# The last 64 keys of two batches in one Value fill

**Trace summary.** How to read it: one execution, slowest core, us unless ns; L and a number is a source line. 1 busy time by engine, 2 the same in 40 slices (tenths; PEclk the granted TensorE clock), 3 DMA queues, 4 the chain that set the end, 5 groups by cost and what they waited for, 6 DMA issues and landing times.

```text
span 1892.5 us, 46247 instructions
## 1 busy us (share of the span) xinstructions
PE 1848.7 (98%) x20648; PEld 1348.5 (71%) x20648; DVE 1015.1 (54%) x2434; ACT 744.9 (39%) x1137; POOL 53.3 (3%) x44
## 2 busy tenths in 40 slices
PE   7999999999999999999999999999999999998998
PEld 6777777777777777777777777777777775555544
DVE  6454545454545454545455555555455545455875
ACT  4243434343434343434343434343434332334464
POOL 0000000000000000000000000000000002151000
PEclk9999999999999999999999999999999999998999
DMA  5010101020202020101010101010101004424000
GB/s 198 23 49 23 50 18 54 4 69 2 71 2 71 1 69 3 58 15 57 16 56 16 52 20 45 27 45 27 46 27 46 27 2 152 157 91 135 2 17 29
DMA packets 58373, 88.54 MB, mean 47 GB/s; under 512 B 19264, under 2 KB 35648, under 8 KB 56896
## 3 DMA queue, kind: packets, MB, share of 16 engines
q1 hardware_dynamic: 58176, 85.59, 14.1%
HBM read 81.39 MB, written 4.19 MB: 45 GB/s over the span
## 4 chain that ended last, share of the span: by engine, by line
PE 92%; DVE 3%; DMA 2%; issue 2%; ACT 2%; SPq 0%; DVEq 0%; ACTq 0%
PE PS L349 23%; PE PS L350 20%; PE PS L351 20%; PE PS L420 6%; PE PS L403 6%; PE PS L439 5%; PE PS L856 5%; PE PS L887 3%; PE PS L930 1%; DMA raw<-in_w_down 1%; DMA raw<-in_w_gate 1%; DMA c_raw<-in_ctx 0%; PE PS L922 0%; ACT prob L542 0%; ACT tern_gate L1064 0%
## 5 line engine op out<-in xcount | busy, mean ns | idle before, releaser
L349 PE MATMUL PS<-c_hi,wk_hi 128*128 128x512 f32 (+2 forms) x1024 | 374.5, 366 | 9.6 <-DVE c_lo L1576 9.6
L350 PE MATMUL PS<-c_lo,wk_hi 128*128 128x512 f32 (+2 forms) x1024 | 354.6, 346 | 0.3 <-issue 0.3
L351 PE MATMUL PS<-c_hi,wk_lo 128*128 128x512 f32 (+2 forms) x1024 | 351.4, 343 | 0.0
L349 PE MATMUL PS<-wv_hi,c_hi 128*128 128x512 f32 (+1 forms) x832 | 339.7, 408 | 0.6 <-DVE kT L502 0.6
L350 PE MATMUL PS<-wv_lo,c_hi 128*128 128x512 f32 (+1 forms) x832 | 330.1, 397 | 0.0
L351 PE MATMUL PS<-wv_hi,c_lo 128*128 128x512 f32 (+1 forms) x832 | 326.3, 392 | 0.0
L500 ACT ACTIVATE kT<-PS,bk_col 128x512 f32<-128x512 f32 (+2 forms) x176 | 111.4, 633 | 518.1 <-PE PS L351 518.1
L610 DVE CUSTOM_DVE_ANT_0 prob<-PS,nmask,nmax 128x402 f32<-128x402 f32 x384 | 221.2, 633 | 155.6 <-issue 155.6
L349 PEld LDWEIGHTS PS<-c_hi,wk_hi 128*128 128x128 f32 x1024 | 192.3, 188 | 113.8 <-issue 58.6
L542 ACT ACTIVATE prob<-prob,nmax 128x1608 f32<-128x1608 f32 x128 | 208.4, 1632 | 19.9 <-DVE nmax L610 19.9
L351 PEld LDWEIGHTS PS<-c_hi,wk_lo 128*128 128x128 f32 x1024 | 192.8, 188 | 23.2 <-issue 0.4
(11 more groups left out here) (176 smaller groups left out, 1756.1 us busy)
## 6 DMA issues: line engine op xcount, KB each, us to landing
c_raw<-in_ctx SPq DMA_DIRECT2D x31, 1024.0 KB, 5.4
c_raw<-in_ctx SPq DMA_DIRECT2D x16, 644.0 KB, 4.9
c_raw<-in_ctx SPq DMA_DIRECT2D x18, 512.0 KB, 4.1
raw<-in_w_gate SPq DMA_DIRECT2D x1, 4096.0 KB, 13.3
raw<-in_w_up SPq DMA_DIRECT2D x1, 4096.0 KB, 13.2
raw<-in_w_down SPq DMA_DIRECT2D x1, 4096.0 KB, 14.9
x_n<-in_x SPq DMA_DIRECT2D x1, 2048.0 KB, 15.6
x_res<-in_x SPq DMA_DIRECT2D x2, 1024.0 KB, 6.3
```

What stands on the lines that cost most here:

```text
L349: pe.matmul(psum, lh, rh, start=(i == 0), stop=False)
L350: pe.matmul(psum, lh, rl, start=False, stop=False)
L351: last = pe.matmul(psum, ll, rh, start=False, stop=(i == n - 1))
```

**Old kernel.**

| | before |
|---|---|
| time, median of 3 (lowest to highest) | 1889.01 us (1888.22 to 1891.98) |
| profiled execution, its time | 1894.31 us |
| profiled execution, its span | 1892.5 us |
| TensorE matmul busy | 1848.7 us, 98% of the span |
| VectorE busy | 1015.1 us, 54% |
| ScalarE busy | 744.9 us, 39% |
| TensorE on the chain that ended last | 92% |
| mean granted TensorE clock | 0.995 of full speed |

**Computes.**

```python
def _L0_xattn_ref(q, k, v, mask, w_q, b_q, w_k, b_k, w_v, b_v, w_o, b_o):
    # q: layernorm(x), 16 x 64 x 512; k = v = ctx_1024, 16 x 1601 x 512; 16 heads of 32
    query = split_heads(q @ w_q.T + b_q)
    key = split_heads(k @ w_k.T + b_k)
    value = split_heads(v @ w_v.T + b_v)
    scores = jnp.einsum('bhqd,bhkd->bhqk', query, key) / np.sqrt(D_K)
    scores = jnp.where(mask == 0, jnp.float32(-1000000000.0), scores)
    attn = jax.nn.softmax(scores, axis=-1)
    x = jnp.einsum('bhqk,bhkd->bhqd', attn, value)
    x = x.transpose(0, 2, 1, 3).reshape(B, S, D_MODEL)
    return x @ w_o.T + b_o
```

**Patch.** The 65 rows of a batch's last chunk are cut into 64 rows and one row. The 64 rows of two neighbouring batches are loaded side by side into a tile of 128 columns, split into high and low parts, and share one fill. That fill is made in the prelude (batches 0 and 1) and at the end of each odd batch b (batches b+1 and b+2); even batches leave fill 14 out. The upper 64 rows of the result, of the odd batch, are parked in `v_pair` and moved to `v_sb` by a transfer when the batch before has been weighed. Row 1600 of all 16 batches is loaded element by element in the prelude, computed in one more fill after the query fills, and one row of it per batch is moved to `v_sb` by a transfer.

```diff
+LAST = CH - 1
+PAIRED = S2 % P // S * S
+SHARED_FILL = 14
+def shared_fills_saved(b):
+    return (b + 1) // 2
...
-        x_hi = rest.put("x_hi", [P, RT, KC, P], F32R)
+        x_hi = Area(kT_at + 4 * HG * S2W, kT_end).put("x_hi", [P, RT, KC, P], F32R)
...
+        def shares(b):
+            return b % 2 == 1
...
+            elif i == LAST:
+                pe.wait_ge(pair_hi_ready, shared_fills_saved(b) + 1)
+                pe.wait_ge(pair_lo_ready, shared_fills_saved(b) + 1)
+                mm = split_products(pe, PS[:, bank, :], [
+                    (pair_hi[:, k, :], pair_lo[:, k, :], wv_hi[:, k, :], wv_lo[:, k, :]) for k in range(KC)])
...
-                        for phase, chunks in ((-1, EARLY_V[-2:]), (0, LATE_V[-2:])):
+                        for phase, chunks in ((-1, EARLY_V[-3:]), (0, LATE_V[-2:])):
...
+                        if not shares(b - 1):
+                            pe.wait_ge(pair_moved, 16 * ((b + 1) // 2))
+                        pe.wait_ge(end_there, 16 * (b + 1))
...
             for n in range(13 - 2 * s, NF[s]):
-                fill(n)
+                if (s, n) != (1, SHARED_FILL) or shares(b):
+                    fill(n)
...
+                if i == LAST:
+                    if not first:
+                        eng.wait_ge(pair_moved, 16 * ((b + 1) // 2))
+                    copy(eng_name, eng, v_sb[0:PAIRED, i, :], src[0:PAIRED, :])
+                    ins = copy(eng_name, eng, v_pair[P - PAIRED:P, :], src[P - PAIRED:P, :])
+                else:
+                    ins = copy(eng_name, eng, v_sb[:, i, :], src)
...
+        def split_pair(eng_name, eng, b):
+            n = shared_fills_saved(b) + 1
+            if eng_name == "act":
+                eng.wait_ge(pair_loaded, 32 * n)
+                eng.activation(pair_hi[:, :, :], pair_raw[:, :, :], ACT.Copy).then_inc(pair_hi_ready, 1)
+            else:
+                eng.wait_ge(pair_hi_ready, n)
+                eng.tensor_tensor(pair_lo[:, :, :], pair_raw[:, :, :], pair_hi[:, :, :].bitcast(F32),
+                                  ALU.subtract).then_inc(pair_lo_ready, 1)
...
+        def load_pair(sp, b):
+            for i in range(2):
+                sp.dma_start(pair_raw[:, :, i * PAIRED:(i + 1) * PAIRED],
+                             ctx[b + i, :, :, P * LAST:P * LAST + PAIRED]).then_inc(pair_loaded, 16)
+        def place_last_rows(sp, b):
+            if b % 2 == 1:
+                sp.dma_start(v_sb[0:PAIRED, LAST, :], v_pair[P - PAIRED:P, :]).then_inc(pair_moved, 16)
+            sp.dma_start(v_sb[PAIRED:PAIRED + 1, LAST, :], v_ends[b:b + 1, :]).then_inc(end_there, 16)
...
+            load_pair(sp, 0)
             sp.dma_start(x_n[:, :, :], x.rearrange("(t p) d -> p t d", p=P)).then_inc(x_loaded, 16)
...
+            sp.wait_ge(ends_padded, 1)
+            for k in range(KC):
+                sp.dma_start(ends_raw[:, k, 0:B], ctx[:, :, k, S2 - 1].rearrange("b p -> p b"),
+                             allow_slow_non_contiguous=True).then_inc(ends_loaded, 16)
+            sp.wait_ge(pre_emptied["act"], PRE_E["act"])
+            place_last_rows(sp, 0)
             for b in range(B - 1):
+                if shares(b):
+                    sp.wait_ge(filled, fill_count(b - 2, 1, SHARED_FILL))
+                    load_pair(sp, b + 1)
                 for j in TILE_ORDER:
                     sp.wait_ge(filled, fill_count(b, 0, TILE_LAST[j]))
                     load_tile(sp, b + 1, j)
+                sp.wait_ge(pv_done, per_batch(b, 2 * HG, 2 * HG + 1))
+                place_last_rows(sp, b + 1)
...
-            pool.memset(kT[:, :, S2P:S2W], 0.0)
+            pool.memset(ends_raw[:, :, B:P], 0.0).then_inc(ends_padded, 1)
             pool.memset(nmask[:, S2:S2W], PADDED).then_inc(pads_ready, 1)
             pool.wait_ge(pre_filled, len(PRE_FILLS))
+            pool.memset(kT[:, :, S2P:S2W], 0.0)
...
+            act.wait_ge(ends_loaded, 16 * KC)
+            act.activation(ends_hi[:, :, :], ends_raw[:, :, :], ACT.Copy).then_inc(ends_hi_ready, 1)
             xq(*PRE_FILLS[RT:])
...
+            mm = split_products(pe, PS[:, bank, :], [
+                (ends_hi[:, k, :], ends_lo[:, k, :], wv_hi[:, k, :], wv_lo[:, k, :]) for k in range(KC)])
+            mm.then_inc(pre_filled, 1)
```

More of the change, by code:

```diff
@@ L85 @@
 TILE_LAST = [max(n for n in range(NF[0]) if FILLS[0][n][1] == j) for j in range(TILES)]
+assert FILLS[1][SHARED_FILL][0] == "v" and FILLS[1][SHARED_FILL][2] == LAST and FILL_ENGINES[1][SHARED_FILL] == "act"
+assert PAIRED == S and S2 == P * LAST + PAIRED + 1
 NE = {e: ALL_ENGINES.count(e) for e in ("act", "dve")}
@@ L171, in build @@
         after_tiles = one.at
+        kT_at = one.at
         kT = one.put("kT", [P, G, S2W])
         v_sb = one.put("v_sb", [P, CH, D])
+        kT_end = one.at
         nmask = one.put("nmask", [P, S2W])
@@ L184, in build @@
         bk_col, bv_col, bq_col, bq_neg = (one.put(n, [P, G]) for n in ("bk_col", "bv_col", "bq_col", "bq_neg"))
+        pair_hi = one.put("pair_hi", [P, KC, P], F32R)
+        pair_at = one.at
+        pair_raw = one.put("pair_raw", [P, KC, P])
+        pair_lo = Area(pair_at).put("pair_lo", [P, KC, P], F32R)
+        v_pair, v_ends = one.put("v_pair", [P, D]), one.put("v_ends", [P, D])
         turns_at = one.at
@@ L200, in build @@
         rest = Area(after_turns)
-        x_hi = rest.put("x_hi", [P, RT, KC, P], F32R)
+        x_hi = Area(kT_at + 4 * HG * S2W, kT_end).put("x_hi", [P, RT, KC, P], F32R)
+        ends_hi = rest.put("ends_hi", [P, KC, P], F32R)
+        ends_at = rest.at
+        ends_raw = rest.put("ends_raw", [P, KC, P])
+        ends_lo = Area(ends_at).put("ends_lo", [P, KC, P], F32R)
         stat, mv = rest.put("stat", [P, RT, 6]), rest.put("mv", [P, RT, 2])
@@ L281, in build @@
         hi_ready, lo_ready = sem("hi_ready"), sem("lo_ready")
+        ends_loaded, ends_padded = sem("ends_loaded"), sem("ends_padded")
+        ends_hi_ready, ends_lo_ready = sem("ends_hi_ready"), sem("ends_lo_ready")
+        pair_loaded, pair_hi_ready, pair_lo_ready = sem("pair_loaded"), sem("pair_hi_ready"), sem("pair_lo_ready")
+        end_there, pair_moved = sem("end_there"), sem("pair_moved")
         filled = sem("filled")
@@ L300, in build @@
         OB = 3
-        PRE_FILLS = [("x", t, 0) for t in range(RT)] + [("q", g, h) for g in range(G) for h in range(2)]
+        PRE_FILLS = [("x", t, 0) for t in range(RT)] + [("q", g, h) for g in range(G) for h in range(2)] + [("ends", 0, 0)]
         pre_ring = Ring([0, 1, 2], ["dve" if f[0] == "x" or f[2] else "act" for f in PRE_FILLS])
@@ L312, in fill_count @@
         def fill_count(b, s, n):
-            return b * sum(NF) + (NF[1] + order_of(s, n) + 1)
+            return b * sum(NF) + (NF[1] + order_of(s, n) + 1) - shared_fills_saved(b)
         def emptied_at(b, o):
@@ L318, in emptied_at @@
             before = FILL_ENGINES[1].count(e)
-            return emptied[e], b * NE[e] + (before + sum(x == e for x in ALL_ENGINES[:o + 1]))
+            saved = shared_fills_saved(b) if e == "act" else 0
+            return emptied[e], b * NE[e] + (before + sum(x == e for x in ALL_ENGINES[:o + 1])) - saved
         def emptied_count(b, s, n):
             if s < 0:
-                e, rank = emptied_at(b, order_of(1, n))
-                return e, rank - NE[ALL_ENGINES[order_of(1, n)]]
+                return emptied_at(b - 1, order_of(1, n))
             return emptied_at(b, order_of(s, n))
@@ L335, in bank_emptied @@
                 return emptied_at(b, max(m for m in same if m < o))
-            e, value = emptied_at(b, same[-1])
-            return e, value - NE[ALL_ENGINES[same[-1]]]
+            if same[-1] == order_of(1, SHARED_FILL) and not shares(b - 1):
+                same.pop()
+            return emptied_at(b - 1, same[-1])
+        def shares(b):
+            return b % 2 == 1
         def per_batch(b, n, value):
@@ L430, in weigh @@
                     if s == 0:
-                        for phase, chunks in ((-1, EARLY_V[-2:]), (0, LATE_V[-2:])):
+                        for phase, chunks in ((-1, EARLY_V[-3:]), (0, LATE_V[-2:])):
                             for m in range(NF[phase]):
                                 if FILLS[phase][m][0] == "v" and FILLS[phase][m][2] in chunks:
-                                    pe.wait_ge(*emptied_count(b, phase, m))
+                                    if FILLS[phase][m][2] < LAST or shares(b - 1):
+                                        pe.wait_ge(*emptied_count(b, phase, m))
+                        if not shares(b - 1):
+                            pe.wait_ge(pair_moved, 16 * ((b + 1) // 2))
+                        pe.wait_ge(end_there, 16 * (b + 1))
                 g = HG * s + h
@@ L505, in empty_fill @@
                     eng.wait_ge(pv_done, per_batch(b, 2 * HG, 2 * HG * s + 1))
-                m = chunk_rows(i)
-                ins = copy(eng_name, eng, v_sb[0:m, i, :], src[0:m, :])
+                if i == LAST:
```

(26 more changed lines are left out.)

**Predicted.** TensorE, busy for 98% of the span, was taken to set the time: 1889.0 us, less 19.5 for seven fewer fills, plus 2 given back in the prelude, makes 1871.5 us, range 1867 to 1881.

**Outcome.** Faster: a run takes 1.0% less time than it did.

The changed kernel takes 1872.46 us (median of 4 runs, 1870.14 to 1876.16); the kernel before, run beside it, 1890.49 us (median of 4, 1888.22 to 1893.90). The ratio is 0.9899, with a 95% interval of 0.9884 to 0.9915: faster by 1.0%. The medians are 18.0 us apart; the ratio's interval stands for 16 to 22 us.

The account below looks back on a forecast made before the run.

Parts of the forecast that it names:

- A fill was priced by the distance of its starts: TensorE, end of a batch: a fill that goes saves 2.79 us; seven fewer save 19.5 us.
- 65 stationary columns cost as much as 128: Last chunk's matmuls on TensorE: a shared fill with 128 columns takes as long as one with 65, 2.79 us.
- No new wait within the batches: Added splits and second copy fall on ScalarE and VectorE, busy 39% and 54%: no new wait beyond tenths of a microsecond.
- The give-back in the prelude: Prelude: about 1 us for handover and start, plus 1 us taken for a row 1600 stall; 2 in the sum.
- a longer handover from the last prelude fill to the first scores: End of prelude: the 1.1 us wait also takes in GpSimd's key padding; with the start, about 1 us.
- the start: Start of the kernel: the pair's load and split come in; together with the handover, about 1 us.
- a stall for row 1600: Prelude: pieces land near 65 us, TensorE can run until about 63; some 3 us possible, 1 us taken.
- The small pieces: Row 1600's load in the prelude: 8192 four-byte pieces at 73 ns each take 37 us over 16 engines.
- the rival in which the pieces hold TensorE for 114 us: Prelude: pieces on four DMA engines take 149 us, land near 177 us; kernel some 1985 us; chance of slower 0.04.

**Why the prediction was right.**

The forecast was 1871.5 us, between 1867 and 1881; measured were 1872.46 us. Against the kernel that ran beside it, 17.5 us of gain were forecast and 18.0 measured.

**The cause of the gain.** In each of the eight even batches TensorE no longer does twelve matmuls, and it had no other reason to wait there. Their second phases became 2.77 us shorter each, 22.1 us in all; the prelude gave 3.6 us back, which leaves 18.5 us. With the old matmuls put back on TensorE alone, and everything else of the change kept, the kernel took 1894.7 us beside 1891.9 for the kernel before: the whole gain was gone, so it was TensorE's time. With the shared fill in seven odd batches cut from twelve matmuls to one, it took 1854.9 us, 17.6 us less than the changed kernel; the eleven starts that fall away are 2.57 us in each fill, 18.0 us in seven.

**A fill was priced by the distance of its starts.** The profile gives one matmul 0.39 to 0.42 us; twelve by that price would be 4.8 us, and seven fills 34 us, nearly twice what came. The prediction took 2.79 us, from the start of a fill to the start of the work behind it, and the phases then showed 2.77. Matmuls overlap, so a row's mean duration must not be multiplied by its count.

**65 stationary columns cost as much as 128.** That was read from the starts and held: 2.55 us from the first to the last of twelve matmuls with 65, 2.57 with 128. The smaller weight load is shorter in the profile of the kernel before (between the bars: us in all, mean ns of one), but it runs beside the matmul before it.

```profile
L349 PEld LDWEIGHTS PS<-wv_hi,c_hi 128*128 128x128 f32 x768 | 144.1, 188 | 38.6 <-DVE kT L502 0.9
L349 PEld LDWEIGHTS PS<-wv_hi,c_hi 128*65 128x65 f32 x64 | 8.7, 136 | 5.4
```

The Trainium skill, page "TensorE: Matmul & The Clock Gate", section "LDWEIGHTS (loading the stationary operand)", says that a load's time goes by the stationary columns, about columns / 1.2 ns. By that formula an estimate for the two loads is 54 and 107 ns; the measured difference of 52 ns agrees, but both loads are some 80 ns longer, and the measurement decides. The same page of the Trainium skill, section "Step-by-step: what each phase is for", says that the next load overlaps the running matmul. There the Trainium skill also says that the stream goes by the moving columns, 512 in both cases here; the equal distances agree with both.

**No new wait within the batches.** The prediction allowed tenths of a microsecond. The odd second phases, which got the extra split and the second copy, went from 49.63 to 49.65 us, and scores still start 0.3 us after the last fill's last matmul. From the first scores to the last phase TensorE's waits add up to 4.4 us, where they were 6.0. The moved rows land in 2.0 and 2.4 us (medians of the two transfers), and half a batch, some 48 us, passes before they are weighed.

**The give-back in the prelude, beyond the new fill, was put at 2 us; 0.7 us can be read, made of other parts.** The prediction named three: a longer handover from the last prelude fill to the first scores, the start, and a stall for row 1600. The handover shrank by 0.13 us, and the stall was nothing. Of the start, 0.43 us show, a longer wait in the row transposes behind the pair's second copy; what comes before scatters by 1.9 us between profiles of the same prelude. The other 0.42 us came from a place that the prediction didn't think of, the new address of the rows' high part: with that tile moved, the query fills of the kernel before took 22.48 us in place of 21.98. That 2 us came so close for the whole is in part luck. The times don't decide between 0.7 and 2: with the old matmuls put back the kernel was 0.8 to 5.1 us slower than before, of which the new fill is 2.9.

**The small pieces were mis-sized by a factor of 8.** The prediction gave each of 8192 four-byte pieces 73 ns, the mean of a queue whose packets had about 1.5 KB each, and so let them land near 65 us. They had landed at 37 us and took 9 ns of one DMA engine each. The possible stall of 3 us, and the rival in which the pieces hold TensorE for 114 us, didn't come about: ScalarE wanted them 18 us later.

**What is left over.** The two profiles differ by 24.2 us, more than the 18.0 us of the medians. Some 1.1 us lie in first phases, which scatter in both kernels, and 4.5 us behind the last scores, where nothing was changed. In the five profiles that last stretch lasts 315.5 and 314.9 us in the two kernels without the change and 310.5 to 311.6 in the three with it. TensorE's mean granted clock in it, mostly the upper of its two levels, is 0.97 in the first two and 0.98 in the other three, so the clock is one candidate for a part of it. Whether the change has a hand in that was not tested. The times speak against 4.5 us: the kernel with the fills put back should then have been faster than the kernel before and was slower, 1.0016 with an interval of 1.0004 to 1.0027.

**What to carry to other kernels.**

Where one engine is busy without a gap, work taken from it is worth its length to the end, and its length is the distance between its starts, not the mean duration of a pipelined instruction. A matmul with a half-filled stationary side cost a whole one here, so remainders of neighbouring batches are worth putting together, even if some rows must then be parked and moved by a transfer, if the transfer has time: here half a batch, some 48 us, for a transfer of 2.4 us. A price for small transfers should be taken from small transfers: the mean of a queue of large packets was eight times too high here.

**What the runs showed of the hardware.**

The address of a moving operand can change a matmul's time slightly. With the rows' high part in its old place the query fills' matmuls started 0.2269 us apart on average (from the second one on), in its new place 0.2321 us, both in the changed kernel and in the kernel before with that tile moved, with the same shapes and the same granted clock of 1.00. The Value fills stand at 0.2327 us in the kernel before, like the slower of the two. What property of the address it is was not tried.

Four-byte DMA packets took 9 ns of one engine each, 6274 of them in 5 us over 16 engines that were busy for 70%.
